# Attention kernel with a layer norm: the values' bias added to the rows of the last two query blocks ahead of time, their rows loaded earlier, last vector work reordered

### What does this kernel compute?

```python
lV = x @ Wlv + blv
local_scores = jnp.where(adj, (masked_x @ Wlq) @ (x @ Wlk).T * scale, -1e9)
max_score = max(row maximum of local_scores, global_scores, es)
le, ge, ee = exp(local_scores - max_score), exp(global_scores - max_score), exp(es - max_score)
denom = sum(le) + ge + ee
res = le / denom @ lV + ge / denom * gV + ee / denom * eV
y = x + jnp.maximum(res, masked_x)
out = (y - mean(y)) / sqrt(var(y) + 1e-5)          # along the row of 256
```

### Which lines change?

- `x_end` and `mx_end`, the rows of x and masked x for block 15, move from a slot of `ring` into `end_rows_in`, which shares its memory with one half of `q_in` (queries of block 14, not used after step 119). They are loaded once the scores of step 119 are ready, in place of late in the tail. The rows of x for block 14 are loaded into `q_raw` (as `x_late`), whose queries are used up too.
- In steps 124, 125 (two) and 126 VectorE adds blv to both blocks' rows of x and takes it from both blocks' rows of masked x: four instructions of 128x512. Since max(a + b, m) + x = max(a, m - b) + (x + b), the bias instructions of these two blocks are gone: `add_bias(14)` (two, 128x256) and one in each of `finish_sums(0)` and `finish_sums(1)`.
- In the list behind the loop, `merge(14)` stands before the last `low_parts` where `add_bias(14)` stood, and `base(15)` stands after `moments(14)`.
- `normalise(14)` now waits for the store of block 13's rows, as no load lies between.

```diff
@@ -81,6 +81,8 @@
         one = sb("one", [P, 4], FP32)
         consts = sb("consts", [P, 4], FP32)
         q_raw = sb("q_raw", [P, DC, QB], FP32)
+        with ExitStack() as early:
+            end_rows_in = sb("end_rows_in", [P, 2, QT, D], FP32, early)
         q_in = sb("q_in", [P, 2, 2, DC, QB], F32R)
         mask_in = sb("mask_in", [P, 2, GW], U8)
...
@@ -581,6 +584,7 @@
     half_shifted, half_exp_done, half_hi_ready, half_lo_ready = (sem("half_shifted"), sem("half_exp_done"),
                                                                  sem("half_hi_ready"), sem("half_lo_ready"))
     end_loaded, end_self_loaded, end_summed = sem("end_loaded"), sem("end_self_loaded"), sem("end_summed")
+    x_late_loaded, biased = sem("x_late_loaded"), sem("biased")
     end_steps, end_rstd_made, end_rows, end_stored = sem("end_steps"), sem("end_rstd_made"), sem("end_rows"), sem("end_stored")
     FREE_EARLY = 4
     TOPS = GB + 1
...
@@ -591,14 +595,14 @@
     HW = GW // 2
     halves = [slice(0, HW), slice(HW, GW)]
     END_HIGH = 7
-    END_ROWS, END_SELF = (NG - LAG_PV - 1) % RING, (NG - LAG_PV) % RING
+    END_SELF = (NG - LAG_PV - 1) % RING
 
     def first_of(t, n):
 
         return (t - n) // GB if t >= n and (t - n) % GB == 0 and (t - n) // GB < NB else None
 
-
-    x_end, mx_end = (ring[:, END_ROWS, QT * D * n:QT * D * (n + 1)].rearrange("p (t d) -> p t d", d=D) for n in range(2))
+    x_end, mx_end = end_rows_in[:, 0], end_rows_in[:, 1]
+    x_late = q_raw
     e_end = ring[:, END_SELF, 0:QT * EO].rearrange("p (t d) -> p t d", d=EO)
     sum_end = top[:, 0:QT * OW].rearrange("p (t d) -> p t d", d=OW)
...
@@ -638,10 +642,14 @@
 
             def end_in():
                 sp.wait_ge(pv_done, NG - LAG_PV)
+                sp.dma_start(e_end, e_dram[LB]).then_inc(end_self_loaded, 16)
+
+            def end_rows_loads():
+                sp.wait_ge(scores_ready, GB * LB)
+                sp.dma_start(x_end, x_rows[LB]).then_inc(end_loaded, 16)
                 sp.dma_start(mx_end, mx_rows[LB]).then_inc(end_loaded, 16)
-                sp.dma_start(x_end, x_rows[LB]).then_inc(end_loaded, 16)
-                sp.wait_ge(pv_done, NG - LAG_PV + 1)
-                sp.dma_start(e_end, e_dram[LB]).then_inc(end_self_loaded, 16)
+                sp.wait_ge(q_split, NB)
+                sp.dma_start(x_late[:], x_rows[LB - 1]).then_inc(x_late_loaded, 16)
 
             for b in range(NB + 2):
                 mask_group(GB * b + 2)
...
@@ -657,7 +665,9 @@
                     sp.wait_ge(q_split, b + 1)
                     sp.dma_start(q_raw[:], q_dram[b + 1]).then_inc(q_loaded, 16)
                 mask_group(GB * b + 3)
-                if 0 <= b - 2 < LB:
+                if b == LB:
+                    end_rows_loads()
+                if 0 <= b - 2 < LB - 1:
                     x_in(b - 2)
                 mask_group(GB * b + 4)
                 if 0 <= b - 1 < LB:
...
@@ -864,9 +874,17 @@
                     nc.vector.scalar_tensor_tensor(total[:, t, 0:D], blv[:], total[:, t, D:OW], total[:, t, 0:D],
                                                    ALU.mult, ALU.add).then_inc(bias_added, 1)
 
+            def bias_rows(to, op, done, count):
+                dve.wait_ge(done, count)
+                nc.vector.tensor_tensor(to, to, blv[:].unsqueeze(1).broadcast_to([P, QT, D]), op).then_inc(biased, 1)
+
             def merge(e):
+                if e == LB - 1:
+                    dve.wait_ge(part_added, e + 1)
+                    dve.wait_ge(biased, 4)
                 nc.vector.reciprocal(rden[:], total[:, :, D]).then_inc(rden_made, 1)
-                dve.wait_ge(bias_added, QT * (e + 1))
+                if e < LB - 1:
+                    dve.wait_ge(bias_added, QT * (e + 1))
                 dve.wait_ge(rden_made, e + 1)
                 dve.wait_ge(mx_loaded, 16 * (e + 1))
                 for t in range(QT):
...
@@ -875,8 +893,10 @@
 
             def add_rows(e):
                 dve.wait_ge(merged, QT * (e + 1))
-                dve.wait_ge(x_loaded, 16 * (e + 1))
-                nc.vector.tensor_tensor(total[:, :, 0:D], total[:, :, 0:D], y_rows[:], ALU.add).then_inc(y_ready, 1)
+                if e < LB - 1:
+                    dve.wait_ge(x_loaded, 16 * (e + 1))
+                rows = y_rows if e < LB - 1 else x_late
+                nc.vector.tensor_tensor(total[:, :, 0:D], total[:, :, 0:D], rows[:], ALU.add).then_inc(y_ready, 1)
 
             def moments(e):
                 dve.wait_ge(y_ready, e + 1)
...
@@ -897,25 +917,23 @@
 
             def finish_sums(t):
                 y = sum_end[:, t, 0:D]
-                n = 8 * t
+                n = 7 * t
                 dve.wait_ge(end_summed, t + 1)
                 dve.wait_ge(base_made, QT * LB + t + 1)
                 nc.vector.scalar_tensor_tensor(sum_end[:, t], sums(LB, t)[:, 0:OW], part_w[:, LB % 2, t, 0:1],
                                                e_end[:, t, ES:ES + OW], ALU.mult, ALU.add).then_inc(end_steps, 1)
                 dve.wait_ge(end_steps, n + 1)
-                nc.vector.scalar_tensor_tensor(y, blv[:], sum_end[:, t, D:OW], y, ALU.mult, ALU.add).then_inc(end_steps, 1)
                 nc.vector.reciprocal(end_rden[:, t:t + 1], sum_end[:, t, D:OW]).then_inc(end_steps, 1)
-                dve.wait_ge(end_steps, n + 3)
-                dve.wait_ge(end_loaded, 32)
+                dve.wait_ge(end_steps, n + 2)
                 nc.vector.scalar_tensor_tensor(y, y, end_rden[:, t:t + 1], mx_end[:, t],
                                                ALU.mult, ALU.max).then_inc(end_steps, 1)
+                dve.wait_ge(end_steps, n + 3)
+                nc.vector.tensor_tensor(y, y, x_end[:, t], ALU.add).then_inc(end_steps, 1)
                 dve.wait_ge(end_steps, n + 4)
-                nc.vector.tensor_tensor(y, y, x_end[:, t], ALU.add).then_inc(end_steps, 1)
+                nc.vector.bn_stats(end_stats[:, t], y).then_inc(end_steps, 1)
                 dve.wait_ge(end_steps, n + 5)
-                nc.vector.bn_stats(end_stats[:, t], y).then_inc(end_steps, 1)
+                nc.vector.bn_aggr(end_moments[:, t], end_stats[:, t]).then_inc(end_steps, 1)
                 dve.wait_ge(end_steps, n + 6)
-                nc.vector.bn_aggr(end_moments[:, t], end_stats[:, t]).then_inc(end_steps, 1)
-                dve.wait_ge(end_steps, n + 7)
                 nc.vector.tensor_scalar(end_var[:, t:t + 1], end_moments[:, t, 1:2], EPS, None, ALU.add).then_inc(end_steps, 1)
 
             def finish_rows():
...
@@ -951,6 +969,13 @@
                     low_parts(t - LAG_EXP)
                 if 0 < i < GB - 1:
                     running_max(t)
+                if t == GB * LB + 4:
+                    bias_rows(x_end, ALU.add, end_loaded, 32)
+                if t == GB * LB + 5:
+                    bias_rows(mx_end, ALU.subtract, end_loaded, 32)
+                    bias_rows(x_late[:], ALU.add, x_late_loaded, 16)
+                if t == GB * LB + 6:
+                    bias_rows(mx_in[:], ALU.subtract, mx_loaded, 16 * LB)
                 if (e := first_of(t, GB + 9)) is not None:
                     base(e)
                 if (e := first_of(t, GB + 11)) is not None:
...
@@ -985,12 +1010,11 @@
             low_parts(g + 5)
             shift_scores(g + 7)
             low_parts(g + 6)
-            add_bias(LB - 1)
+            merge(LB - 1)
             low_parts(g + 7)
-            merge(LB - 1)
-            base(LB)
             add_rows(LB - 1)
             moments(LB - 1)
+            base(LB)
             finish_sums(0)
             norm_shift(LB - 1)
             finish_sums(1)
...
@@ -1053,6 +1077,8 @@
 
             def normalise(e):
                 act.wait_ge(shift_ready, e + 1)
+                if e == LB - 1:
+                    act.wait_ge(y_stored, 16 * e)
                 for t in range(QT):
                     nc.scalar.activation(y_rows[:, t], total[:, t, 0:D], ACT.Identity, bias=shift[:, t:t + 1],
                                          scale=rstd[:, t:t + 1]).then_inc(normed, 1)
...
@@ -1128,7 +1154,7 @@
                     inverse_std(e)
             inverse_std(LB - 1)
             for t in range(QT):
-                pool.wait_ge(end_steps, 8 * (t + 1))
+                pool.wait_ge(end_steps, 7 * (t + 1))
                 nc.gpsimd.tensor_tensor(end_rstd[:, t:t + 1], end_var[:, t:t + 1], consts[:, 0:1], ALU.pow).then_inc(end_rstd_made, 1)
```

More of the change, by code:

```diff
@@ L94, in build @@
             nc, sb, pb, sem, x, mx, mask, out, q_dram, e_dram, k_hi, k_lo, v_hi, v_lo, g_val, blv, ident, one, consts,
-            q_raw, q_in, mask_in, q_loaded, q_hi_done, q_split, mask_loaded, *prologue_ends)
+            q_raw, q_in, end_rows_in, mask_in, q_loaded, q_hi_done, q_split, mask_loaded, *prologue_ends)
 def prologue(nc, sb, pb, sem, xT, mxT, w, mask, q_dram, e_dram, k_hi, k_lo, v_hi, v_lo, g_val, blv, ident, one, consts,
@@ L530, in attention @@
```

(2 more changed lines are left out.)

### What did one profiled run look like?

How to read it: one execution, slowest core, us unless ns; L and a number is a source line. 1 busy time by engine, 2 the same in 40 slices (tenths; PEclk the granted TensorE clock), 3 DMA queues, 4 the chain that set the end, 5 groups by cost and what they waited for, 6 DMA issues and landing times. The chain is left out here.

```text
span 832.0 us, 16114 instructions
## 1 busy us (share of the span) xinstructions
PE 821.0 (99%) x6726; PEld 813.4 (98%) x6726; DVE 674.4 (81%) x823; ACT 366.8 (44%) x466; POOL 304.9 (37%) x246
## 2 busy tenths in 40 slices
PE   9999999999999999999999999999999999999996
PEld 8999999999999999999999999999999999999995
DVE  6754898697888888787878788787979788787988
ACT  6533044353444434444443444434444444434473
POOL 0001325343543435343443434443434434353311
PEclk9999999999999999999999999999999999999998
DMA  8487221111112121112121120212111120211120
GB/s 289 127 266 263 58 60 37 46 51 58 53 54 56 42 58 35 59 51 65 46 64 52 45 64 21 58 55 62 52 59 51 45 65 29 68 40 45 46 64 25
DMA packets 50085, 57.89 MB, mean 70 GB/s; under 512 B 4576, under 2 KB 40032, under 8 KB 50016
## 3 DMA queue, kind: packets, MB, share of 16 engines
q1 hardware_dynamic: 49744, 56.64, 22.4%
q10 hardware_dynamic: 272, 0.26, 0.1%
HBM read 44.24 MB, written 12.65 MB: 68 GB/s over the span
## 5 line engine op out<-in xcount | busy, mean ns | idle before, releaser
L695 PE MATMUL s_ps<-q_in,k_hi 128*128 128x256 f32 x2048 | 373.2, 282 | 0.0
L695 PEld LDWEIGHTS s_ps<-q_in,k_hi 128*128 128x128 f32 x2048 | 315.4, 188 | 0.0
L695 PE MATMUL s_ps<-q_in,k_lo 128*128 128x256 f32 x1024 | 288.3, 282 | 0.0
L1088 POOL MEMSET ring<- 128x1024 f32 x128 | 121.9, 956 | 430.4 <-PE o_ps L737 352.5
L735 PE MATMUL o_ps<-v_hi,p_hi 128*128 128x258 f32 x960 | 273.7, 285 | 0.6 <-POOL p_lo L1096 0.4
L737 PE MATMUL o_ps<-v_hi,p_lo 128*128 128x258 f32 x960 | 270.8, 282 | 0.0
L736 PE MATMUL o_ps<-v_lo,p_hi 128*128 128x256 f32 x960 | 269.8, 281 | 0.0
L1024 ACT ACTIVATE ring<-ring 128x1024 f32<-128x1024 f32 x126 | 133.7, 1061 | 294.4 <-DVE ring L810 294.4
L780 DVE COPY_PREDICATED ring<-mask_in,s_ps 128x1024 f32<-128x1024 uint8 x128 | 170.7, 1334 | 96.8 <-PE s_ps L695 96.8
L695 PEld LDWEIGHTS s_ps<-q_in,k_lo 128*128 128x128 f32 x1024 | 193.0, 189 | 0.0
L735 PEld LDWEIGHTS o_ps<-v_hi,p_hi 128*128 128x128 f32 x960 | 181.5, 189 | 1.1 <-POOL p_lo L1096 0.6
(11 more groups left out here) (143 smaller groups left out, 632.5 us busy)
## 6 DMA issues: line engine op xcount, KB each, us to landing
mask_in<-in_mask SPq DMA_DIRECT2D x128, 128.0 KB, 2.2
self_values<-e_out SPq DMA_DIRECT2D x16, 260.0 KB, 2.7
stage<-in_mxT SPq DMA_DIRECT2D x8, 512.0 KB, 4.4
queries<-q_out SPq DMA_DIRECT2D x16, 256.0 KB, 3.2
q_raw<-queries SPq DMA_DIRECT2D x16, 256.0 KB, 3.2
e_in<-self_values SPq DMA_DIRECT2D x15, 260.0 KB, 2.8
mx_in<-in_mx SPq DMA_DIRECT2D x15, 256.0 KB, 2.8
y_rows<-in_x SPq DMA_DIRECT2D x15, 256.0 KB, 2.8
```

What stands on the lines that cost most here:

```text
L695: last = nc.tensor.matmul(s_ps[:, j % 2, QB * k:QB * (k + 1)], a[:, c, at], q_in[:, b % 2, h, c], start=(n == 0), stop=(n == len(steps) - 1))
L1088: nc.gpsimd.memset(ring[:, slot], MASKED).then_inc(slot_filled, 1)
```

### How long did it take before?

| | |
|---|---|
| time, median of 3 | 834.16 us (834.03 to 834.32) |
| the profiled execution's own time | 833.69 us |
| its span | 832.0 us |
| TensorE, VectorE, ScalarE, GpSimd busy | 99%, 81%, 44%, 37% |
| granted TensorE clock | 0.997 |
| span's chain of waits, last 12.7 us | VectorE, with two short GpSimd pieces |
| last matmul of the kernel | starts 823.58, 0.28 us long |
| `finish_sums(1)`, first instruction | starts 825.63 |
| `norm_shift(14)` just ahead of it | starts 825.53 |
| mask of step 125 on VectorE | starts 779.03, after 0.74 us of idle time |
| VectorE from 784.84 to the last fold of the maximum, 794.40 | no idle time |
| mask of step 127 | starts 790.59 |

### Did it help?

New time over old: 1.0029, so close to no change.

The changed kernel takes 836.9 us (median of 7 runs, 836.11 to 837.74) against 834.16 us (median of 7, 833.95 to 834.83). The ratio is 1.0029, 95% interval 1.0019 to 1.0039: slower by 0.29%, about 2.4 us. Forecast was 833.6 us.

A forecast was written before the change was run, and what follows sets the result against it. VectorE was taken to bound the end of the kernel. The tail's -1.85 us and the delay's +1.4 us summed to -0.45, rounded up a little for slack in the tail: 833.6 us, range 832.3 to 834.8.

The forecast's parts named there:

- The tail's saving: Behind the loop: merge(14) hidden in place of the bias, 1.05 us, and finish_sums without bias instructions, 0.80; 1.85 us saved.
- The additions' plain delay: Steps 124 to 126: one of four 0.69 us additions fits idle time; mask of step 127 and last fold 1.5 us late.
- The step that failed: Behind the last fold: TensorE's turn of the maximum, the spread and everything after move by about 1.4 us.
- The forecast's way to slower: Four additions cost their full 0.69 us before the turn, merge not hidden: +2.8 - 0.8, 836.1 us; chance of slower 0.06.

### Why was the prediction wrong?

**The main cause.** The change lost because the four bias additions pushed the last folds of the running maximum into a GpSimd split of a probability tile. The fold of 128x512 took 2.77 us in place of 0.69; TensorE idled 2.93 us before it could turn the maximum, and 1 us after it ran again its granted clock fell to 1.2 GHz for about 3.4 us. With the additions kept and only GpSimd's split held back until the folds were done, the fold took 0.69 us and the kernel 834.33 us against 835.1 before, ratio 0.9994 (0.9985 to 1.0003); with the change as it stands the ratio is 1.0029 (1.0019 to 1.0039).

**The tail's saving: right.** Forecast were 1.85 us from the merge of block 14 hidden behind a wait and two bias instructions fewer in the last block. With the four additions left out (and the rows of blocks 14 and 15 without their bias), the stretch from step 122 to the last row instruction took 65.68 us, before 67.52: 1.84 less, ratio 0.9972 (0.9961 to 0.9984) for the whole kernel. The mechanism fits too: in the changed kernel the second half of block 15 starts 1.44 us sooner behind the last split (forecast 1.45) and takes 0.40 us less (forecast 0.40).

**The additions' plain delay: right.** The forecast was that one addition fits into 0.74 us of idle time, that the others meet only 0.32, and that the mask of step 127 comes 1.5 us late. It came 1.44 us late. With GpSimd's split held back this was also all: from step 122 to the last row 67.09 us, 0.43 less than before, where the forecast sum was -0.45.

**The step that failed.** The forecast let "the turn, the spread and everything behind them, TensorE included, move by about 1.4 us". It took the last folds to keep their lengths when they come later, and so put what GpSimd does beside them at nothing. In the kernel before, the second fold ended at 794.40 and GpSimd's split of group 119 began at 794.54:

```profile
793.97 0.43 DVE L800 TENSOR_TENSOR top<-top 128x256 f32<-128x256 f32 x1
794.54 2.38 POOL L1096 TENSOR_TENSOR p_lo<-ring,p_hi 128x1024 fp32r<-128x1024 f32 x1 [2.56 <-ACT p_hi L1028]
794.99 0.43 DVE L804 TENSOR_REDUCE tops<-turned 128x2 f32<-128x256 f32 x1 [0.53 <-PE turned L703]
```

The forecast looked at what waits for the fold (the turn) and not at what runs beside it. Counted from the mask of step 122, the split begins 32.73 us later in both kernels; a 1.4 us shift of VectorE alone makes the two meet. By the traces from step 122 on, the sum is:

| | forecast, us | measured, us |
|---|---|---|
| shorter tail | -1.85 | -1.84 |
| plain delay of the folds | +1.4 | +1.41 (67.09 - 65.68) |
| fold held by GpSimd's split | 0 | +2.08 (2.77 - 0.69) |
| the rest, the lower clock | 0 | +0.82 |
| sum | -0.45 | +2.47 (69.99 - 67.52) |

The 0.82 us is what is left of 69.99 - 67.09 = 2.90 after the 2.08. That it is the clock is read from the traces: the matmuls behind the turn are 0.22 us apart where they are otherwise 0.12, and from the turn to the first shift of scores it is 3.00 us, against 2.15 with the split held back. In two variants of the change (two of the additions left out; two of them moved to step 122) the matmuls were 0.21 us apart from the turn on, and the same stretch took 3.42 and 3.49 us. No run took the clock's fall away and left the idle time.

**The forecast's way to slower.** It named 836.1 us, by additions at full work and a merge that isn't hidden. Neither happened, and the way that did happen is not of that kind: it doesn't grow with the work added. With two of the additions left out the ratio was still 1.0021 (1.0012 to 1.0030). The range of 832.3 to 834.8 was built around a sum of small shifts and had no room for a meeting.

**How the hold works.** The runs show both orders. Where GpSimd's split starts first, VectorE's instruction ends somewhat less than one length of its own after the split (the fold, held for 2.08 us by a split that began 0.12 us ahead of it, 0.54 us after). Where VectorE's addition starts first, GpSimd's split is the longer one: 2.87 us in place of 2.4. Both instructions read two operands in SBUF. The Trainium skill (SBUF — State Buffer, "Who interferes with whom") says the same: a VectorE instruction with two SBUF inputs contends with a GpSimd instruction that reads SBUF, and whichever comes first holds the shared port for the whole instruction while the other blocks. The trace agrees, with 2.77 us for the fold. By the same section an instruction with at most one SBUF input isn't held, outside the modes in which VectorE uses both of its ports. The trace agrees here too: the maximum's reduction from PSUM took 0.43 us at 794.99, in the midst of the split of 794.54 to 796.92 in the kernel before.

**The same again, by the experiment that missed.** With two of the additions moved to step 122, where VectorE idled 1.04 us, they took 3.50 us together and not about 1.3, since a split of GpSimd's (2.86 us) began 0.09 us after the first; the kernel took 837.73 us against 835.1 before. Idle time of one engine isn't a free place if the instruction needs what the neighbour holds.

### What carries over to other kernels?

Before you put work on VectorE, or shift what is there, lay GpSimd's timeline beside it: find the VectorE instructions with two SBUF inputs, above all those that TensorE waits for, and see whether a GpSimd instruction that reads SBUF starts less than the shift behind one of them. If they can meet, order them with a semaphore (here one wait on GpSimd won back 2.9 us by the traces), or give the critical instruction a PSUM input (by the rule above; no run here tried it). An instruction much longer than its siblings of the same shape is the sign of it: it is counted as busy, not as a wait, so views of waits don't show it. A forecast range has to hold the full length of the neighbour's instruction and what TensorE's clock may lose behind the gap.

### What did the runs show of the hardware?

- An instruction that is held shows as busy and long. The fold of 128x256 took 2.44 us in place of 0.42, the one of 128x512 2.77 and 2.72 in place of 0.69. The table of waits has no entry for it.
- TensorE lost its clock around rather short idle times: after 2.93, 2.71 and 2.77 us idle in three runs its granted clock was 0.65, 0.51 and 0.50 in the next 3 us; after 0.86 us idle it stayed at 1.00. In the first of them the engine ran for 1 us at full rate before it fell; in the other two its first matmuls were slow already. The kernel with no additions shows it at its start: 1.89 us idle up to 10.38, full rate for 0.6 us, then a clock of 0.51 from 11 to 13; after 1.11 us at the same place in the changed kernel it stayed at 1.00.
- The start of the kernel moves by itself: the mask of step 122 began at 761.8 to 764.2 us in six profiled executions whose engines do the same up to there. TensorE's wait for the first low part of the keys was 0.17, 0.47, 1.11 and 1.89 us in four of them and does not show in the other two. The latest, 764.18, is the execution with the 1.89 us and the slow clock behind it.
